# First graph convolution walked by pairs of edge groups, in-degrees and node sums made in the setup

## What was changed

`gcn1` now takes two groups of edges and two node tiles in a step, 49 steps in place of 98. The rows of the two groups lie side by side (`k h c`), so each operation on edge rows is 512 wide where it was 256, and one transpose carries the 64 features of both groups on 128 partitions. The segmented scan stays one per group, on the high and the low 64 partitions, with its carry copied across partitions. The ones row is gone: in-degrees come from `degrees()`, a scan over run lengths made once in the setup. The sum of each node's row is taken in the setup loop (`xsum`), from the node tile that is loaded there, so `gcn1` no longer reduces and scales it. One of the two additions to an edge row (the bias row) goes from DVE to POOL. A node tile's parts are spread over five half steps: DVE, ACT and PE each take the parts of several tiles in the orders that the diff shows. Some tiles of `gcn1` go from two buffers to one, node rows from four to eight. The two groups' results are stored by separate DMAs from interleaved rows; the earlier stage's two stores to `xs` become one. `tile_at(n, j, half, by)` gives the node tile that lies `by` half steps before half step (n, half). The diff is cut to its core: the step of POOL, the step of ACT, the setup's new work on DVE, DVE's parts and step, and the step of PE, in this order.

```diff
-            for n in range(NG + 1):
+            for n in range(NQ):
                 j = n % 4
-                if n < NG:
-                    need(pool, s_row, s_row_at(n - 4, "scaled"))
+                need(pool, s_row, s_row_at(n - 4, "scaled"))
+                for h in (1, 0):
                     for k in range(K):
-                        gather(E2G[j][:, k, :], e2, eidx[:, NG - 1 - n, 1, k:k + 1], s_eg[j])
-                if n >= 1:
-                    m, i = n - 1, (n - 1) % 4
-                    pool.wait_ge(s_nl[i], 16 * (m // 4 + 1))
-                    need(pool, s_nfin, n_fin_at(m - 4, "out"))
-                    pool.tensor_tensor(X1[i][:, :, :], X0[i][:, :, :], bnrow[:, 1:2, :].to_broadcast([P, R, C]), ALU.add).then_inc(s_n1, 1)
+                        gather(E2G[j][:, k, h, :], e2, eidx[:, NG - 2 - 2 * n + h, 1, k:k + 1], c_g[j])
+                pool.wait_ge(s_xsl[n % 2], 16 * (n // 2 + 1))
+                pool.tensor_tensor(XSL[n % 2][:, :, :], XSL[n % 2][:, :, :], bnrow[:, 1:2, :].to_broadcast([P, 2 * K, C]), ALU.add).then_inc(s_xs1, 1)
+                for half in range(2):
+                    t, u = tile_at(n, j, half, 0)
+                    pool.wait_ge(s_nl[u], 16 * (t // 8 + 1))
+                    pool.tensor_tensor(X1[u][:, :, :], X1[u][:, :, :], bnrow[:, 1:2, :].to_broadcast([P, R, C]), ALU.add).then_inc(s_n1, 1)
...
-            run4(act, gcn1)
+                for half in range(2):
+                    def node(part, by):
+                        t, x = tile_at(n, j, half, by)
+                        if not outside(t, ND):
+                            part(t, x)
+
+                    def src(part, by):
+                        if not outside(n - by, NQ):
+                            part(*back(n, j, rounds, by)[0:2])
+
+                    node(node_root, 0)
+                    if half:
+                        src(src_root, 0)
+                    node(node_out, 2)
+                    node(node_turned, 0)
+                    if half:
+                        src(src_result, 2)
+                    else:
+                        src(src_square, 0)
+                    node(node_hidden, 1)
+                    if half:
+                        src(src_turned, 0)
+                    node(node_square, -1)
+
+            node_square(0, 0)
...
             def aux_columns(n, j, rounds):
                 if outside(n):
                     return
+                dve.wait_ge(s_xl[j], 16 * rounds)
+                dve.tensor_reduce(xsum[:, n, :], xt[j][:, :, :], AX, ALU.add)
                 need(dve, s_xw[j], 16 * (rounds - 1))
-                held(dve)
                 dve.tensor_copy(xxt[j][:, :, C:XW], aux[:, bass.ds(n, 1), :, :].rearrange("p a r f -> p (a r) f")).then_inc(s_xau, 1)
...
+            def degrees():
+                unit = ones[0:NG, 0:1].to_broadcast([NG, GE])
+                down = same[0:NG, ::-1]
+                degree_chain(dve.tensor_copy(full[0:NG, :], rawd[0:NG, 0:GE]))
+                degree_chain(dve.tensor_copy(runs[0:NG, :], rawd[0:NG, 1:GE + 1]))
+                degree_chain(dve.tensor_tensor(same[0:NG, :], full[0:NG, :], runs[0:NG, :], ALU.is_equal))
+                degree_chain(dve.tensor_tensor_scan(runs[0:NG, ::-1], down, unit, 0.0, ALU.mult, ALU.add))
+                degree_chain(dve.tensor_tensor_scan(full[0:NG, ::-1], down, unit, 1.0, ALU.mult, ALU.mult))
+                steps[0] += 1
...
+                dve.wait_ge(s_dg, 10)
+                degree_chain(dve.tensor_copy(carry[0:NG, :], bank[5][0:NG, 3 * P:3 * P + 1]))
+                degree_chain(dve.tensor_tensor_scan(runs[0:NG, ::-1], down, unit, carry[0:NG, :], ALU.mult, ALU.add))
+                steps[0] += 1
+                dve.wait_ge(s_dg, 13)
+                degree_chain(dve.reciprocal(full[0:NG, :], runs[0:NG, :]))
+                steps[0] += 1
+                dve.wait_ge(s_dg, 15)
+                dve.tensor_copy(disd[:, :, :].rearrange("p g k -> p k g"), bank[6][:, :].rearrange("p (k g) -> p k g", g=P)[:, :, 0:NG])
...
+                if p == DEG_STEP:
+                    degrees()
...
+            def src_x1(n, j, rounds):
                 s = j % 2
-                dve.wait_ge(s_eg[j], 64 * rounds)
-                dve.tensor_tensor(T0[s][:, :, :], E2G[j][:, :, :], row4(0), ALU.mult).then_inc(s_row, 1)
+                dve.wait_ge(c_g[j], 128 * (2 * last_round(j, 4, NQ) + rounds))
+                dve.tensor_tensor(X1S[:, :, :], E2G[j][:, :, :, :].rearrange("p k h c -> p (k h) c"), pair_row(0), ALU.mult).then_inc(s_row, 1)
                 dve.wait_ge(s_row, s_row_at(n, "scaled"))
-                dve.wait_ge(s_xsl[j], 16 * rounds)
-                dve.tensor_tensor(T1[s][:, :, :], T0[s][:, :, :], XSL[j][:, :, :], ALU.add).then_inc(s_row, 1)
-                dve.wait_ge(s_row, s_row_at(n, "added"))
-                dve.tensor_tensor(X1S[s][:, :, :], T1[s][:, :, :], row4(1), ALU.add).then_inc(s_row, 1)
+                dve.wait_ge(s_xs1, n + 1)
+                dve.tensor_tensor(X1S[:, :, :], X1S[:, :, :], XSL[s][:, :, :], ALU.add).then_inc(s_row, 1)
                 dve.wait_ge(s_row, s_row_at(n, "x1"))
-                dve.tensor_reduce(lns[s][:, 0, :], X1S[s][:, :, :], AX, ALU.add).then_inc(s_row, 1)
+                dve.tensor_reduce(lns[s][:, 0, :], X1S[:, :, :], AX, ALU.add).then_inc(s_row, 1)
+
...
+            def src_centre(n, j):
+                s = j % 2
                 dve.wait_ge(s_row, s_row_at(n, "sum"))
                 dve.tensor_scalar(lns[s][:, 1, :], lns[s][:, 0, :], 1.0 / C, None, ALU.mult).then_inc(s_row, 1)
                 dve.wait_ge(s_row, s_row_at(n, "mean"))
-                dve.tensor_tensor(xcs[s][:, :, :], X1S[s][:, :, :], wide(lns[s][:, 1, :]), ALU.subtract).then_inc(s_row, 1)
-
...
+            def src_sumsq(n, j):
+                dve.wait_ge(s_sq, 2 * n + 1)
+                dve.tensor_reduce(lns[j % 2][:, 2, :], sqs[:, :, :], AX, ALU.add).then_inc(s_nrm, 1)
+
...
+            def src_scan(n, j, high):
                 s = j % 2
-                first = isinstance(n, int) and n == 0
+                first = high and isinstance(n, int) and n == 0
+                here, there = (slice(C, P), slice(0, C)) if high else (slice(0, C), slice(C, P))
+                before = MG[1 - s] if high else MG[s]
...
+            def node_centre(t, x):
+                dve.wait_ge(s_n1, t + 1)
                 held(dve)
...
+                dve.tensor_tensor(xcn[x % 2][:, :, :], X1[x][:, :, :], wide(cell(xsum, t, slice(None))), ALU.subtract).then_inc(s_nrow, 1)
...
+                    def node(part, by):
+                        t, x = tile_at(n, j, half, by)
+                        if not outside(t, ND):
+                            part(t, x)
+
+                    inside = not outside(n, NQ)
+                    if not half and not outside(n + 1, NQ):
+                        src_cells(n + 1, (j + 1) % 4)
+                    node(node_result, 4)
+                    node(node_sumsq, 0)
+                    if inside:
+                        if half:
+                            src_sumsq(n, j)
+                        else:
+                            src_x1(n, j, rounds)
+                    node(node_normal, 0)
+                    if inside:
+                        if half:
+                            src_normal(n, j)
+                        else:
+                            src_centre(n, j)
+                    node(node_centre, -1)
+                    if not outside(n - 1, NQ):
+                        src_scan(*back(n, j, rounds, 1)[0:2], high=not half)
...
+                    def node(part, by):
+                        t, x = tile_at(n, j, half, by)
+                        if not outside(t, ND):
+                            part(t, x)
+
+                    def src(part, by):
+                        if not outside(n - by, NQ):
+                            part(*back(n, j, rounds, by)[0:2])
+
+                    node(node_rows, 3)
+                    if not half:
+                        src(src_flags, 1)
+                    node(node_layer2, 2)
+                    node(node_turn, 0)
+                    if half:
+                        src(src_rows, 2)
+                    node(node_layer1, 1)
+                    if half:
+                        src(src_turn, 0)
+
+            pairs(pe, gcn1, 2)
```

More of the change, by code:

```diff
@@ L135, in prefix_tiles, with one, run_tiles @@
                 with ExitStack() as stack:
-                    return tuple(stack.enter_context(nc.sbuf_tensor(*a)) for a in (
-                        ("lo", [P, 2, ND, R], F32), ("loi", [P, 2, NC], I32), ("lot", [P, 2, NC], I32)))
+                    def one(*a):
+                        return stack.enter_context(nc.sbuf_tensor(*a))
+                    return (one("lo", [P, 2, ND, R], F32), one("loi", [P, 2, NC], I32), one("lot", [P, 2, NC], I32),
```

(177 more changed lines are left out.)

278 lines of the change are left out of this document (89 added, 189 removed).

## What the kernel has to compute

```python
h = jnp.maximum(_layernorm(x, axis=-1), 0.0)
x = x + _L0_gnn_ref(h, edge_index, ...)   # two edge convolutions (MLP on edges, segment max), each with a batch norm
h = jnp.maximum(_layernorm(x, axis=-1), 0.0)
x = x + _L1_gnn_ref(h, edge_index, W1, b1, W2, b2)

# _L1_gnn_ref: self loops are added, so every node has deg >= 1
deg = jax.ops.segment_sum(jnp.ones_like(dst, dtype=x.dtype), dst, num_segments=N)
deg_inv_sqrt = jnp.where(deg > 0, jax.lax.rsqrt(jnp.maximum(deg, 1.0)), 0.0)
def gcn_conv(x, src, dst, deg_inv_sqrt, W, b):
    h = x @ W
    msg = h[src] * (deg_inv_sqrt[src] * deg_inv_sqrt[dst])[:, None]
    return jax.ops.segment_sum(msg, dst, num_segments=N) + b
h = jax.nn.relu(gcn_conv(x, src, dst, deg_inv_sqrt, W1, b1))    # 64 -> 128
out = jax.nn.relu(gcn_conv(h, src, dst, deg_inv_sqrt, W2, b2))  # 128 -> 64
```

## Baseline

| what | value |
|---|---|
| median time of 3 runs | 3682.73 us (3681.87 to 3684.89) |
| the profiled execution: its time / span | 3676.15 / 3674.3 us |
| PE busy over the span | 2439.9 us (66%) |
| DVE busy | 2738.9 us (75%) |
| ACT busy | 1360.3 us (37%) |
| POOL busy | 2485.8 us (68%) |
| mean granted TensorE clock | 0.636 |
| from first to last L1457 (first dense layer of a node tile) | 1626.8 to 2616.1 us |

### One profiled run, no edit

How to read it: one execution, slowest core, us unless ns; L and a number is a source line. 1 busy time by engine, 2 the same in 40 slices (tenths; PEclk the granted TensorE clock), 3 DMA queues, 4 the chain that set the end, 5 groups by cost and what they waited for, 6 DMA issues and landing times.

```text
span 3674.3 us, 53138 instructions
## 1 busy us (share of the span) xinstructions
PE 2439.9 (66%) x9456; PEld 1159.6 (32%) x9456; DVE 2738.9 (75%) x6770; ACT 1360.3 (37%) x2699; POOL 2485.8 (68%) x2459
## 2 busy tenths in 40 slices
PE   6961125566656666646777777777678878778876
PEld 2211112222223333323333333333334444444443
DVE  7995566777767777778887788887677777777775
ACT  0004533333323333334444444444343433333333
POOL 5777777777757777755555555555377777777776
PEclk9985556666666666666555555555676666665666
DMA  1119944444444544434434343444322232222221
GB/s 40 25 25 313 333 132 118 127 125 121 128 107 72 78 77 77 78 75 105 105 102 102 102 101 103 103 102 103 87 64 60 60 62 58 60 60 57 57 57 21
DMA packets 329944, 347.30 MB, mean 95 GB/s; under 512 B 115174, under 2 KB 222488, under 8 KB 329874
## 3 DMA queue, kind: packets, MB, share of 16 engines
q1 hardware_dynamic: 254608, 272.44, 23.2%
q0 software_dynamic: 75264, 74.16, 16.1%
q10 hardware_dynamic: 2, 0.00, 0.0%
HBM read 194.46 MB, written 155.75 MB: 95 GB/s over the span
## 4 chain that ended last, share of the span: by engine, by line
POOL 26%; issue 17%; PE 16%; DVE 8%; ACT 3%; DMA 1%; DVEq 0%; ACTq 0%; POOLq 0%; SPq 0%
POOL GF L538 19%; POOL out L611 7%; PE bank L1457 4%; PE bank L1466 4%; PE bank L1438 3%; PE bank L1451 2%; PE bank L1444 2%; DVE HN L1158 2%; ACT HTN L737 1%; ACT sqs L718 1%; ACT lnn L721 1%; DVE lnn L1155 1%; DMA GF<-ag,eidx 1%; DVE lnn L1170 0%; DVE OB L1165 0%
## 5 line engine op out<-in xcount | busy, mean ns | idle before, releaser
L538 POOL DMA_INDIRECT GF<-e,eidx x784 | 770.7, 983 | 263.4 <-issue 212.7
L611 POOL DMA_INDIRECT out<-XD,sidx x392 | 413.7, 1055 | 130.6 <-issue 116.9
L538 POOL DMA_INDIRECT XD<-in_x,gidx x392 | 389.8, 994 | 151.1 <-issue 126.2
L538 POOL DMA_INDIRECT GF<-xx,gidx x392 | 403.6, 1030 | 119.4 <-issue 119.4
L538 POOL DMA_INDIRECT GF<-ag,eidx x392 | 381.7, 974 | 146.1 <-issue 118.9
L595 POOL TENSOR_TENSOR X<-X,bnrow 128x512 f32<-128x512 f32 x98 | 124.4, 1269 | 369.4 <-DMA X<-in_x 369.3
L1438 PE MATMUL bank<-ident,HN 128*128 128x128 f32 x392 | 107.2, 428 | 184.8 <-DVE HN L1158 184.8
L1324 PE MATMUL bank<-ident,HP 128*128 128x128 f32 x196 | 54.6, 434 | 243.8 <-DVE HP L905 243.8
L1308 PE MATMUL bank<-ohc,ohp 128*128 128x392 bf16 x784 | 196.5, 337 | 28.0 <-DVE ohc L847 22.2
L1505 PE MATMUL bank<-ident,ZD 128*65 128x128 f32 x392 | 103.9, 416 | 150.0 <-DVE ZD L1267 150.0
L1466 PE MATMUL bank<-HTN,gw 128*64 128x512 f32 x392 | 152.3, 867 | 74.4 <-ACT HTN L737 74.4
(11 more groups left out here) (240 smaller groups left out, 6422.1 us busy)
## 6 DMA issues: line engine op xcount, KB each, us to landing
xx<-xxt SPq DMA_DIRECT2D x98, 272.0 KB, 4.3
e<-MT SPq DMA_DIRECT2D x196, 128.0 KB
xt<-in_x SPq DMA_DIRECT2D x97, 256.0 KB, 4.6
X<-in_x SPq DMA_DIRECT2D x97, 256.0 KB, 3.8
out<-OB SPq DMA_DIRECT2D x97, 256.0 KB, 3.1
hdp<-HDT SPq DMA_DIRECT2D x49, 256.0 KB, 3.6
xs<-GF SPq DMA_DIRECT2D x98, 128.0 KB
m1p<-M SPq DMA_DIRECT2D x49, 256.0 KB, 2.4
```

Source lines behind the costliest of these rows:

```text
L538: pool.indirect_dma_start(out=dest, out_offset=None, in_=table[:, :], in_offset=bass.IndirectOffsetOnAxis(ap=index, axis=0)).then_inc(land ...
L611: pool.indirect_dma_start(out=out[:, :], out_offset=bass.IndirectOffsetOnAxis(ap=sidx[:, NG - 1 - m, k:k + 1], axis=0), in_=XD[:, NG - 1 - ...
```

## Measured

New time over old: 0.9869, so faster.

The kernel after the change takes 3635.95 us (median, 3625.29 to 3645.27), before 3682.3 us: a ratio of 0.9869, 95% interval 0.9854 to 0.9884. By that ratio it is 48 us faster (46 us by the medians), a small gain but clear of the noise; 180 us were forecast, and the time lies above the range. The profiled execution took 3645.27 us, its span is 3643.6 us.

What follows compares the result with a forecast made beforehand. VectorE's fixed order was taken to bound the first graph convolution. 215 us saved over 49 pairs, less 15 us fill and drain and 20 us setup, gave about 180 us net: 3503 us, range 3440 to 3585 us.

Steps and rivals of the forecast that it cites:

- VectorE's fixed order bounds the first graph convolution: First graph convolution before the change: VectorE, busy 793.5 of 990 us, bounds it by its fixed order with TensorE and ScalarE round trips.
- VectorE falls from 16.4 to 12.8 us a pair: First graph convolution: removed node sums, means, reciprocals and bias additions, plus wider edge operations, cut VectorE's time to about 12.8 us.
- POOL (GpSimd) at about 14 us a pair: First graph convolution: eight gathers at 1011 ns with issue gaps, and three additions, make about 14 us on GpSimd.
- TensorE at about 14 us: First graph convolution: TensorE takes 15.1 us a pair at granted clock 0.59 and loses only about 1 us.
- 16 us a pair, hence 215 us saved: First graph convolution: three engines come close together, so a pair falls from 20.4 to 16 us; 49 x 4.4 = 215 us.
- The longer fill and drain, 15 us: First graph convolution: a longer fill and drain of the pipeline takes 15 us off the saving.
- 20 us for the setup: Setup: 66 us of node sums and 12 us of degrees on VectorE mostly fit beside DMA and gathers; 20 us charged.
- The way to the other side: First graph convolution: full round trips keep half steps near 10.4 us, setup pays all 78 us; about 3765 us; slower 0.05.

## Afterwards

### Why the prediction was wrong

The main cause of the outcome: a step of the first graph convolution now takes a pair (two groups of edges and two node tiles), and finishes two node tiles where it finished one. Their output tile OB still has two buffers, and SyncE's program still puts the store of OB behind the stores of two other tables, `hss` and `ag`, which wait for later work of VectorE. So VectorE waits once a pair, 215.3 us in 48 waits, for a buffer whose store has not landed; before the change it did not wait there. That ate most of what the change had saved. With the two stores put earlier in SyncE's order and nothing else touched, the kernel takes 3499.8 us instead of 3636 us (3682 us before); with four buffers and the order kept, 3487.8 us.

Point by point:

- That VectorE's fixed order bounds the first graph convolution: right for the kernel before, as far as its trace shows. VectorE has the most busy time there (793.5 of 990 us). In the kernel after, its order was tied to SyncE's by the store. With that store put early and ScalarE's square put ahead of the hidden layer, so that neither is waited for, VectorE is busy 570.7 of 600 us.
- That VectorE falls from 16.4 to 12.8 us a pair: a little too low. After the change it is busy 417.9 of 600 us with 19.6 us a pair, which is 13.6 us. Part of the difference is operations that took longer than their shape: the product of two 128x8 tiles (`lns<-lns,diss`) took 606 ns on average, where the 128x4 form took 167 ns before.
- POOL (GpSimd) at about 14 us a pair: right (365.7 us busy and 66.8 us of issue gaps in 600 us, 14.1 us a pair). TensorE at about 14 us: it was busy only 10.3 us a pair (314.4 of 600 us), at a granted clock of 0.78 where it had 0.59 before. It was not the bound.
- 16 us a pair, hence 215 us saved: this is the step that failed. A pair took 19.6 us, of 20.4 before, so 49 pairs saved about 43 us. The estimate went by the busy times of the computing engines, 12.8 to 14 us each, and took every buffer as free in time. The wait for the store, 215.3 / 48 = 4.5 us a pair, was not in the sum. Not all of it comes back when it is removed, as VectorE then waits longer for ScalarE's square: with the stores early a pair takes 16.9 us, with four buffers 16.0 us. That the last is the very estimate is partly luck, as VectorE is busy 14.3 us of it and not 12.8.
- The longer fill and drain, 15 us: too high. The stage without its 49 pairs at the steady pace is 975.4 - 959 = 16 us after, and 1014.8 - 1002 = 13 us before.
- 20 us for the setup: 8 us were paid. With the node sums and degrees in the setup, the first edge convolution began 29.6 us later, and VectorE's busy time between 300 and 600 us rose from 176 to 230 us. But GpSimd's gathers for that convolution were already under way: VectorE's wait for them fell from 119.0 to 97.5 us, which makes up 21.5 us. What stayed is close to the 8.5 us by which the first gather of the setup begins later (27.5 to 36.0 us). The prediction did not have this delay: VectorE's first conversion of the edge lists waits until all their loads have landed, and the loads of `rawd` for the degrees are now among them. It begins at 22.7 us, after a wait of 17.3 us that `rawd` ends, where it began at 14.2; yet the degrees first read `rawd` at 534.5 us. No run took that wait out.
- The way to the other side that the prediction named, a full round trip of VectorE, TensorE and ScalarE that keeps each half step near 10.4 us: a half step did stay at 9.8 us, but the round trip was not the main reason. With ScalarE's square moved ahead of the hidden layer, which cuts that trip, the kernel gained 31 us while the store held the pair. With the stores early as well, the same edit gained 108 us (3390.2 us). That way's sum was loose, too: 10.4 us in 98 half steps and 78 us of setup make about 3780 us, not 3765.

That the kernel with the store order mended takes 3499.8 us, close to the 3503 us forecast, is in part a cancellation: a pair then takes 16.9 us instead of 16, while setup, fill and drain cost less than was charged. With ScalarE's order mended too a pair takes 14.2 us. How much of that last gain is due to the granted clock, which is 0.90 there and 0.67 with the stores early alone, these runs do not tell apart.

### What to carry to other kernels

When a step of a pipeline takes more tiles, the same number of buffers lasts for fewer steps. Count for every buffer also the time until its store has landed, from the place of that store in the program of the engine that issues it: a store waits for all that stands in front of it, even if its own data has long been ready. Put a store right behind the wait for its own data, or give the tile enough buffers for the delay. And read a wait on a DMA together with the waits of the queue that issued it: there it shows when the queue was waiting for something else. The same holds for a semaphore that counts several loads: a load that is needed late holds up all that waits for the count.

### What the runs showed of the hardware

A store from interleaved rows, in pieces of 256 bytes, cost SyncE 552 ns to issue (median); the same 128 KB in pieces of 1 KB cost 356 ns.

GpSimd's additions and VectorE's operations on two tiles in SBUF held each other up where they overlapped. Timeline of the kernel with the node tiles' stores put earlier in SyncE's order:

```profile
2104.22 0.69 DVE L1275 SCALAR_TENSOR_TENSOR HN<-xcn,lnn 128x512 f32<-128x512 f32 x1
2104.44 1.60 POOL L619 TENSOR_TENSOR X<-X,bnrow 128x512 f32<-128x512 f32 x1 [1.34 <-DMA X<-in_x]
...
2105.38 0.69 DVE L1241 TENSOR_TENSOR lns<-lns,diss 128x8 f32<-128x8 f32 x1 [0.35 <-DVE lns L1238]
```

POOL's addition starts inside VectorE's `HN<-xcn,lnn` and takes 1.60 us, where the median of its line is 1.27. The 128x8 product then starts inside POOL's addition and ends with it (2106.07 and 2106.04 us); with the stores early and ScalarE's square ahead of the hidden layer, where POOL's additions fall elsewhere, the product takes 169 ns on average. There the operation that is stretched is `HN<-xcn,lnn`, 1222 ns on average instead of 692 before the change. The Trainium skill says in "SBUF — State Buffer", section "Who interferes with whom", that a VectorE instruction with two SBUF inputs contends with a GpSimd instruction that reads SBUF, and that the port pair the two share is an exclusive lock. This trace agrees, with 0.69 us against 0.17 us for the product. The change, which moves the bias addition of the edge rows to GpSimd, gives it three additions in a pair instead of two.

The mean granted TensorE clock of the stage was 0.59 before the change, 0.78 after it, 0.67 with the stores early and 0.90 with the stores early and ScalarE's square ahead, though the matrix work of a pair is the same in the last three. The mean mixes two levels. With the stores early, four matmul instructions of the first dense layer took 2.08 us in a stretch at 0.50 (1.2 GHz, 2098.8 to 2101.0 us); in the kernel after, four took 1.13 us in a stretch at 1.00 (2.4 GHz, 2104.3 to 2105.5 us). What sets the level these runs do not show.
